# A six-stage decoder on eight cores: four score banks, scores as quads of 32-row tiles, filler matmuls, and a separate hand-written order for each engine

## The chip, the cores and the metric

The kernel runs on the 8 NeuronCores of one Trainium2 chip, two sequences of the batch on each core, with no exchange between cores. Its time is the device time in microseconds (us) of the slowest core. TensorE (PE) multiplies matrices and transposes, VectorE (DVE) and ScalarE (ACT) work on tiles in SBUF and PSUM, GpSimd (POOL) does element-wise work in SBUF, and SyncE (SP) issues the DMAs.

## The reference: what is computed

A decoder of two layers is applied to x of shape (16, 128, 256). Six stages follow each other, and each ends with the layer norm of x plus the stage's result:

```python
x = _layernorm(x + _L0_attn_ref(...))    # stage 0, "self": 16 heads of 16, causal
x = _layernorm(x + _L0_xattn_ref(...))   # stage 1, "cross": 32 heads of 8, rotary, over ctx (16, 128, 128)
x = _layernorm(x + _L0_ffn_ref(...))     # stage 2, "lora": 8 experts of rank 8, top 2, gelu, 256 -> 1024 -> 256
x = _layernorm(x + _L1_attn_ref(...))    # stage 3, "latent": 16 heads, low-rank q and kv, rotary, causal
x = _layernorm(x + _L1_xattn_ref(...))   # stage 4, "cross", as stage 1 with other weights
x = _layernorm(x + _L1_ffn_ref(...))     # stage 5, "bit": ternary weights, inputs rounded to 8 bits, silu gate
```

In the attention stages every head computes `softmax(q k^T / sqrt(d)) v` with 128 queries and 128 keys, all in float32.

## The kernel before, in words

Each core holds two sequences, s0 and s1, of 128 tokens. The two sequences pass through the six stages, so there are twelve units of work: (self, s0), (self, s1), (cross, s0) and so on. All weights lie in SBUF; most are loaded in the first 48 us, some into space that an earlier stage has left.

In the attention stages four heads form a group: self and latent have 4 groups for each sequence, the two cross stages 8. The steps of group g have short names, which the order uses as well:

- **S**: the scores of four heads, [128 queries x 512], into a PSUM bank. In self and cross this is one float32 matmul with 64 contraction rows: the keys of the four heads stand side by side in `kdiag`, zero outside their head's rows (GpSimd multiplies them by a mask, step **qkT** or **kT**). A float32 matmul runs as two instructions on TensorE. Causal stages first write the mask with a bfloat16 matmul.
- **R** and **M**: VectorE takes the row maximum and subtracts it (`row_max`, `shifted`). **X**: ScalarE exponentiates. **PT**: TensorE transposes the four blocks of `probs`, and ScalarE copies them to `probsT`. **PV**: TensorE multiplies with the values, four heads in four 32-column tiles; ScalarE copies `ov_sb`. **PO**: TensorE transposes back, and VectorE divides by the row sums (a reciprocal and a multiply).
- After the last group **oT** transposes the outputs, **y** applies the output weights, and `y`, `stats`, `var`, `xn` on VectorE (with `rs` on GpSimd) form z and its layer norm. **xT**, **q**, **qT**, **kx**, **kT**, **v** prepare a cross unit.

PSUM has eight banks. Before, two hold scores (`s_bank`), two the transposed probabilities (`pT_bank`), two the products (`pv_bank`), one (`front`) is shared by the projections of the next unit and one (`back`) by oT, y and the weight products **prep0** to **prep5** of the latent stage. S of group g waits until M of group g-2 has read its bank.

The order of work is one list of step names, `SCHEDULE`, one line for each unit, in which `>` means the other, next unit and `<` the one before. `walk` goes through the list once for each engine, and every engine issues its part of each step in that one common order. There is no planner; every wait is on a semaphore whose count `Phase.at` computes.

Other steps that are named below: **ternary0** to **ternary8** are nine passes of VectorE over 128x2048 weights (L1083, L1085, L1087) that make the ternary weights of the last stage, after **wsum** has summed their magnitudes (**wabs** on ScalarE); **H** and **D** are the hidden layer of lora; **ru** its routing; **Q0** to **Q3** the queries of latent; **GV**, **gate**, **value**, **hidden**, **hscale**, **round**, **hT** the bit stage. **warm** are eleven matmuls on ones while the first weights load.

## Time and profile before

| | |
|---|---|
| Median of 3 runs (lowest, highest) | 258.61 us (257.84, 264.21) |
| The profiled execution's own time | 257.71 us |
| Its span, slowest core (core 6), and all cores | 255.6 us, 251.2 to 255.6 |
| Mean granted TensorE clock of the cores | 0.940 to 0.965 of full |
| Busy share PE, DVE, ACT, POOL | 84%, 68%, 47%, 27% |
| DMA | 17.43 MB, nearly all before 48 us and near 96 to 104 us |

The span is the time from a core's first to its last instruction. Busy shares are means over stages with different limits. Times below are counted from the start of core 6's span. A unit's stages overlap those of the next unit, because the order mixes them.

### The profile page before, as it was taken

The page shows a single profiled execution, that of the slowest core. Times are in us where ns is not written, and L with a number is a line of the kernel's source. Part 1 is how long each engine was busy: PE and PEld are TensorE (multiplying, and loading weights), DVE is VectorE, ACT ScalarE, POOL GpSimd, SP SyncE. Part 2 cuts the span into 40 slices and gives each one's busy share as a digit, 9 for nine tenths or more (in the row PEclk, how much of TensorE's full clock was granted, in tenths as well). Part 3 has the DMA queues.
Part 4 walks back from the last instruction along what each step waited for, and adds up shares of the span by engine and source line. Part 5 has one row for each costly group of instructions (what it writes and reads, how often), then busy time and mean ns, then how long its engine had stood idle before and what let it go on. Part 6 is the DMA issues. An engine that isn't in the chain of part 4 may idle for free.

```text
span 255.6 us, 4323 instructions; the slowest of 8 cores (251.2 to 255.6 us)
## 1 busy us (share of the span) xinstructions
PE 215.6 (84%) x1448; PEld 145.3 (57%) x1448; DVE 174.2 (68%) x450; ACT 120.5 (47%) x289; POOL 68.4 (27%) x91
## 2 busy tenths in 40 slices
PE   8489997898999899888898899989898899683662
PEld 8134454465645458767786789878574355351131
DVE  0296465685668862684488665797898857769983
ACT  2045444347665574676323253334345465644450
POOL 3044017216201000501473033465317300012111
PEclk9999997999999999999999999999999979979555
DMA  5689999200040019300000000000005000000001
GB/s 97 185 188 320 329 277 319 95 0 0 3 164 0 4 67 268 162 0 3 0 1 4 0 0 3 0 3 0 0 0 190 0 0 3 0 0 3 1 0 41
DMA packets 9365, 17.43 MB, mean 68 GB/s; under 512 B 4256, under 2 KB 6560, under 8 KB 8320
## 3 DMA queue, kind: packets, MB, share of 16 engines
q1 hardware_dynamic: 9344, 17.16, 22.4%
q8 instruction: 12, 0.20, 0.3%
q14 instruction: 9, 0.07, 0.1%
HBM read 16.89 MB, written 0.26 MB: 67 GB/s over the span
## 4 chain that ended last, share of the span: by engine, by line
PE 53%; DVE 23%; issue 9%; ACT 6%; POOL 5%; DMA 3%; SPq 0%; POOLq 0%; DVEq 0%; ACTq 0%
PE bank L555 10%; PE bank L564 7%; PE bank L588 6%; DVE row_max L1058 3%; PE bank L728 3%; PE bank L520 3%; PE bank L524 3%; DVE shifted L1066 3%; DMA w_self<-in_self_qkv 3%; PE bank L633 2%; PE bank L693 2%; POOL kdiag L1359 2%; PE bank L463 2%; DVE xs L1130 2%; PE bank L583 2%
## 5 line engine op out<-in xcount | busy, mean ns | idle before, releaser
L1058 DVE TENSOR_REDUCE row_max<-bank 128x4 f32<-128x512 f32 x48 | 32.8, 684 | 12.0 <-PE bank L555 10.6
L841 ACT ACTIVATE probs<-shifted 128x512 f32<-128x512 f32 x48 | 30.3, 632 | 20.1 <-DVE shifted L1066 19.4
L1066 DVE TENSOR_TENSOR shifted<-bank,row_max 128x512 f32<-128x512 f32 x48 | 33.2, 691 | 4.2
L850 ACT COPY probsT<-bank 128x256 f32<-128x256 f32 x96 | 30.7, 370 | 5.4 <-PE bank L564 5.0
L564 PE MATMUL bank<-ident,probs 128*128 128x128 f32 x192 | 32.5, 294 | 0.0
L555 PE MATMUL bank<-kdiag,qkT 64*128 64x512 f32 x80 | 30.8, 640 | 0.8 <-DVE shifted L1066 0.6
L1374 POOL TENSOR_TENSOR rs<-var,minus_half 128x1 f32<-128x1 f32 x12 | 6.6, 548 | 88.5 <-DVE var L1126 88.5
L564 PEld LDWEIGHTS bank<-ident,probs 128*128 128x128 f32 x192 | 22.1, 148 | 9.1 <-issue 7.1
L858 ACT COPY ov_sb<-bank 128x128 f32<-128x128 f32 x40 | 10.6, 265 | 25.3 <-PE bank L588 24.6
L588 PE MATMUL bank<-probsT,v_cross 128*32 128x128 f32 x256 | 17.0, 300 | 5.9 <-ACT probsT L850 5.1
L1359 POOL TENSOR_TENSOR kdiag<-qkT,cross_mask 128x512 f32<-128x512 f32 x16 | 17.2, 1106 | 3.2 <-ACT qkT L809 3.2
L1101 DVE RECIPROCAL rec<-bank 128x4 f32<-128x4 f32 x48 | 8.5, 176 | 13.7 <-PE bank L595 12.6
L588 PEld LDWEIGHTS bank<-probsT,v_cross 128*32 128x32 f32 x256 | 7.6, 112 | 13.1 <-issue 7.0
L1391 POOL TENSOR_TENSOR kdiag<-kdiag 128x512 f32<-128x512 f32 x8 | 10.6, 1324 | 14.4 <-DVE kdiag L1053 7.3
L555 PEld LDWEIGHTS bank<-kdiag,qkT 64*128 64x128 f32 x80 | 8.6, 184 | 8.1 <-issue 4.6
L1103 DVE TENSOR_TENSOR o_sb<-bank,rec 128x32 f32<-128x32 f32 (+2 forms) x48 | 11.3, 235 | 1.7
L595 PE MATMUL bank<-ident,ov_sb 128*128 128x128 f32 x40 | 12.2, 305 | 0.0
L1345 POOL TENSOR_TENSOR qk<-rot_a,rot_b 128x256 f32<-128x256 f32 x4 | 3.8, 952 | 25.3 <-DVE rot_b L1016 25.3
L595 PEld LDWEIGHTS bank<-ident,ov_sb 128*128 128x128 f32 x40 | 5.9, 148 | 7.6 <-issue 6.1
L1130 DVE TENSOR_SCALAR xs<-z,mv,rs 128x256 f32<-128x256 f32 x12 | 7.0, 586 | 4.6 <-POOL rs L1374 4.6
L520 PE MATMUL bank<-qcT,w_cat 128*128 128x128 f32 x64 | 8.8, 281 | 1.4 <-issue 0.9
L693 PE MATMUL bank<-xT,w_lora_w 128*128 128x128 f32 x64 | 9.8, 275 | 0.0
(206 smaller groups left out, 427.0 us busy)
## 6 DMA issues: line engine op xcount, KB each, us to landing
raw<-in_lat_o SPq DMA_DIRECT2D x1, 2048.0 KB, 19.1
w_lora_w<-in_lora_w SPq DMA_DIRECT2D x1, 1280.0 KB, 21.2
raw<-in_lat_kv SPq DMA_DIRECT2D x1, 1024.0 KB, 9.6
w_lora_w<-in_lat_q SPq DMA_DIRECT2D x1, 1024.0 KB, 12.4
w_lora_w<-in_lora_w SPq DMA_DIRECT2D x1, 1024.0 KB, 5.8
raw<-in_bit_gate SPq DMA_DIRECT2D x1, 1024.0 KB, 6.9
raw<-in_bit_val SPq DMA_DIRECT2D x1, 1024.0 KB, 12.3
raw<-in_bit_out SPq DMA_DIRECT2D x1, 1024.0 KB, 14.3
```

The costliest lines, as they stand in the source:

```text
L520: mm = pe.matmul(front[:, j * T:(j + 1) * T], w_cat[:, HG * g + j, 0:128], qcT[:, s, :], start=True, stop=True)
L555: mm = pe.matmul(sbank[:, :], qkT[rows, s, g * 2 // ph.groups, :], keys.rearrange("p h t -> p (h t)"), start=not ph.causal, stop=True)
L564: mm = pe.transpose(pT_bank[j // 2][:, j % 2 * T:(j % 2 + 1) * T], probs[:, g % 2, j, :], ident[:, :])
L588: mm = pe.matmul(pv_bank[g % 2][OVW * j:OVW * (j + 1), 0:T], v[:, s, h * step:h * step + OVW], probsT[:, g % 2, j, :], start=True, stop=True)
L595: pe.transpose(pv_bank[g % 2][:, T:2 * T], ov_sb[:, g % 2, :], ident[:, :]).then_inc(sem["po_ps"], 1)
L693: pe.matmul(bank[q][:, f * T:(f + 1) * T], w["lora_w1"][:, c, cols], xT[:, s, c, :], start=(f == 0 and c == 0), stop=False, skip_group_che ...
L841: nc.scalar.activation(probs[:, g % 2, :, :], shifted[:, g % 2, :, :], ACT.Exp, scale=float(ph.scale)).then_inc(sem["p_exp"], 1)
L850: nc.scalar.copy(probsT[:, g % 2, 2 * j:2 * j + 2, :].rearrange("p h t -> p (h t)"), pT_bank[j][:, 0:2 * T]).then_inc(sem["pT_sb"], 1)
L1058: V.tensor_reduce(row_max[:, g % 2, :], s_bank[g % 2][:, :].rearrange("p (h t) -> p h t", h=HG), AX_X, ALU.max).then_inc(sem["row_max"], 1)
L1066: V.tensor_tensor(shifted[:, g % 2, :, :], s_bank[g % 2][:, :].rearrange("p (h t) -> p h t", h=HG), bc(row_max[:, g % 2, :], 2, T), ALU.su ...
L1130: V.tensor_scalar(xs[:, (ph.index + 1) % 2, s, :], z[:, s, :], mv[:, s, 0:1], rs[:, s, :], ALU.subtract, ALU.mult).then_inc(sem["xn_ready" ...
L1359: P.tensor_tensor(kdiag[:, s, HG * g:HG * (g + 1), :], bc(qkT[:, s, 2 + chunk, :], 1, HG), bc(mask, 2, T), ALU.mult).then_inc(sem["k_diag" ...
```

## The change: what it does

1. **Banks.** `pT_bank` is gone. Scores use a ring of four banks, `s_bank = bank[0:4]`; the transposes of group g are written back into the bank that held its scores, and one copy of 128x512 takes them to `probsT` (before: two copies of 128x256). S therefore waits for the copy of the transposes.
2. **Quads.** In self and cross, S of g = 0 and g = 4 computes four groups at once: four matmuls, each with 32 contraction rows, in the four 32-row strips of the array and into four banks. The columns of the weights are reordered so that each strip holds the heads of one group. In self each strip's scores are made in two halves of 256 columns. The GpSimd products with the mask fall from four of 128x512 to two for a cross sequence, and from two of 128x512 to two of 128x256 for a self sequence.
3. **Fillers.** `fill` issues three 128x128 matmuls on ones into `back`. There are 3 in each of the two units of the second cross stage, 5 in (bit, s0) and 6 in (bit, s1); `warm` has 15 matmuls instead of 11.
4. **Order.** `ORDER` has its own twelve lines for each engine, and `walk` takes the engine's name.
5. Two waits for weights of latent count one transfer more.

```diff
-START = ("warm0 xT warm1 qk qkT angles v S0 S1 R0 M0 sines >xT X0 R1 M1 >qk")
-SCHEDULE = [
...
+ORDER = {
+    "PE": [
...
+        "fill0 fill1 fill2 hT0 fill3 hT1 fill4 y",
+        "xqT GV0 GV1 GV2 GV3 fill0 fill1 fill2 fill3 fill4 fill5 hT0 hT1 y",
...
-def walk(phases, steps):
-
-    for ph, s, name in order_of(phases):
+def walk(phases, steps, engine):
+
+    for ph, s, name in order_of(phases, engine):
...
-        s_bank, pT_bank, pv_bank = bank[0:2], bank[2:4], bank[4:6]
+        s_bank, pv_bank = bank[0:4], bank[4:6]
...
-                    for _ in range((6, 5)[k]):
+                    for _ in range((6, 9)[k]):
+                        pe.matmul(back[:, 0:128], ones[:, :], ones[:, :], start=True, stop=True)
+
+                def fill(s, k, ph=ph):
+
+                    pe.wait_ge(sem["z_ready"], ph.at("z_ready", s, -1))
+                    for _ in range(3):
                         pe.matmul(back[:, 0:128], ones[:, :], ones[:, :], start=True, stop=True)
...
-                    if ph.at("s_sub", s, g - 2) > 0:
-                        pe.wait_ge(sem["s_sub"], ph.at("s_sub", s, g - 2))
...
+                    chunk = g // HG
+                    if ph.at("pT_sb", s, g - 1) > 0:
+                        pe.wait_ge(sem["pT_sb"], ph.at("pT_sb", s, g - 1))
+                    pe.wait_ge(sem["qkT_sb"], ph.at("qkT_sb", s))
+                    if ph.kind == "self":
...
+                        for r in range(HG):
+                            pe.matmul(s_bank[r][:, :], identb[:, :], causal[:, :, :].rearrange("p h t -> p (h t)"),
+                                      start=True, stop=False)
+                        for c in range(2):
+                            pe.wait_ge(sem["k_diag"], ph.at("k_diag", s, c))
+                            for r in range(HG):
+                                rows = slice(32 * r, 32 * r + 32)
+                                mm = pe.matmul(s_bank[r][:, 2 * T * c:2 * T * (c + 1)], qkT[rows, s, c, :],
+                                               kdiag[rows, s, 2 * c:2 * c + 2, :].rearrange("p h t -> p (h t)"),
+                                               start=False, stop=(c == 1))
...
+                        pe.wait_ge(sem["k_diag"], ph.at("k_diag", s, chunk))
+                        for r in range(HG):
+                            rows = slice(32 * r, 32 * r + 32)
+                            keys = kdiag[rows, s, HG * chunk:HG * (chunk + 1), :]
+                            pe.matmul(s_bank[r][:, :], qkT[rows, s, chunk, :], keys.rearrange("p h t -> p (h t)"),
+                                      start=True, stop=True).then_inc(sem["s_ps"], 1)
...
-                        mm = pe.transpose(pT_bank[j // 2][:, j % 2 * T:(j % 2 + 1) * T], probs[:, g % 2, j, :],
-                                          ident[:, :])
-                        if j % 2:
-                            mm.then_inc(sem["pT_ps"], 1)
+                        mm = pe.transpose(s_bank[g % HG][:, j * T:(j + 1) * T], probs[:, g % 2, j, :], ident[:, :])
+                    mm.then_inc(sem["pT_ps"], 1)
...
-                    for j in range(2):
-                        act.wait_ge(sem["pT_ps"], ph.at("pT_ps", s, 2 * g + j))
-                        nc.scalar.copy(probsT[:, g % 2, 2 * j:2 * j + 2, :].rearrange("p h t -> p (h t)"),
-                                       pT_bank[j][:, 0:2 * T]).then_inc(sem["pT_sb"], 1)
+                    act.wait_ge(sem["pT_ps"], ph.at("pT_ps", s, g))
+                    nc.scalar.copy(probsT[:, g % 2, :, :].rearrange("p h t -> p (h t)"),
+                                   s_bank[g % HG][:, :]).then_inc(sem["pT_sb"], 1)
```

The first place is TensorE at the handover from self to the first cross stage. Before, the tail of (self, s1) stood mixed with the preparation of (cross, s0): L433 is xT, L467 q, L474 qT, L555 S, L564 PT, L588 PV, L595 PO.

```order
L433 MATMUL bank6<-ident,xs 128x128 x2
L595 MATMUL bank4<-ident,ov_sb 128x128
L588 MATMUL bank5<-probsT,v_self 32x128 x4
L564 MATMUL bank2<-ident,probs 128x128 x2
L564 MATMUL bank3<-ident,probs 128x128 x2
L467 MATMUL bank6<-w_cross0_q,xT 128x256 x2
L595 MATMUL bank5<-ident,ov_sb 128x128
```

In the changed order the same place reads as follows. L655 is oT and L677 y of (self, s1); L690 are prep0 and prep1, L695 prep2; L524, L488, L461, L501, L508 are kT, v, xT, q, qT of (cross, s0), and L604 is its first quad of scores.

```order
L655 MATMUL bank7<-ident,o_sb 128x128 x2
L677 MATMUL bank7<-w_self,oT 128x256 x2
L690 MATMUL bank7<-raw,w_lora_w1 128x64 x8
L524 MATMUL bank6<-ident,qk 128x128 x2
L690 MATMUL bank7<-raw,w_lora_w1 128x64 x8
L488 MATMUL bank6<-w_cross0_kv,ctxT 128x256
L461 MATMUL bank6<-ident,xs 128x128 x2
L695 MATMUL bank7<-raw 64x256 x4
L501 MATMUL bank6<-w_cross0_q,xT 128x256 x2
L508 MATMUL bank6<-ident,qk 128x128 x2
L604 MATMUL bank0<-kdiag,qkT 128x512
```

What moved: (self, s1) is now finished before (cross, s0) is projected, and three of the six weight products of latent, which stood behind scores of the cross stage, stand between the two.

The second place is VectorE inside (cross, s1) of the second cross stage. Before, two groups follow each other and the third waits for their banks (L1058 is R, L1066 M, L1101 and L1103 the division):

```order
L1058 TENSOR_REDUCE row_max<-bank0 128x4
L1066 TENSOR_TENSOR shifted<-bank0,row_max 128x512
L1101 RECIPROCAL rec<-bank5 128x4
L1103 TENSOR_TENSOR o_sb<-bank5,rec 128x32
L1058 TENSOR_REDUCE row_max<-bank1 128x4
L1066 TENSOR_TENSOR shifted<-bank1,row_max 128x512
```

With the change four groups of one quad follow each other (L1100 is R, L1108 M; L1259 to L1279 belong to the rounding of the next unit's input):

```order
L1100 TENSOR_REDUCE row_max<-bank0 128x4
L1108 TENSOR_TENSOR shifted<-bank0,row_max 128x512
L1100 TENSOR_REDUCE row_max<-bank1 128x4
L1108 TENSOR_TENSOR shifted<-bank1,row_max 128x512
L1259 TENSOR_SCALAR q1<-q1 128x1
L1261 RECIPROCAL q1<-q1 128x1
L1100 TENSOR_REDUCE row_max<-bank2 128x4
L1143 RECIPROCAL rec<-bank4 128x4
L1145 TENSOR_TENSOR o_sb<-bank4,rec 128x32
L1108 TENSOR_TENSOR shifted<-bank2,row_max 128x512
L1100 TENSOR_REDUCE row_max<-bank3 128x4
```

What moved: the four maxima of a quad stand together, and the divisions of older groups are spread between them.

The third place is VectorE after z of (lora, s0). Before, `xn` (L1130) followed the statistics at once. With the change it stands behind wsum (L1114 to L1118), three of the ternary passes and one product of (lora, s1) (L1238); `xn` is L1172:

```order
L1152 TENSOR_TENSOR z<-bank7,c_sb 128x256
L1114 TENSOR_SCALAR gamma<-bank5 128x3
L1230 SCALAR_TENSOR_TENSOR c_sb<-w_lora_b2row,r1,xb 128x256
L1161 BN_STATS stat6<-z 128x6
L1125 TENSOR_SCALAR raw<-raw,gamma 128x2048
L1168 TENSOR_SCALAR var<-mv 128x1
L1127 TENSOR_SCALAR raw<-raw 128x2048
L1129 TENSOR_SCALAR w_self<-raw 128x2048
L1238 TENSOR_TENSOR qkT<-kdiag,o_sb 128x512
L1172 TENSOR_SCALAR xs<-z,mv,rs 128x256
```

What moved: all nine ternary passes are now issued in the two lora units; before, two were in (lora, s1) and seven in latent and the second cross stage.

## Rows read from the trace of the kernel before

**Rows 1.** The page's part 2: granted TensorE clock in 40 slices, tenths of full speed.

```profile
PEclk9999997999999999999999999999999979979555
```

**Rows 2.** The page's part 4, the chain of work that ended last, by engine.

```profile
PE 53%; DVE 23%; issue 9%; ACT 6%; POOL 5%; DMA 3%; SPq 0%; POOLq 0%; DVEq 0%; ACTq 0%
```

**Rows 3.** The page's part 5, one group; busy us, mean ns; idle before, releaser.

```profile
L1359 POOL TENSOR_TENSOR kdiag<-qkT,cross_mask 128x512 f32<-128x512 f32 x16 | 17.2, 1106 | 3.2 <-ACT qkT L809 3.2
```

**Rows 4.** Windows by stage: length; busy (count) of PE, PEld, DVE, ACT, POOL; clock; DMA.

```profile
103.00:130.00 27.00, 23.23 (x170) 19.79 (x168) 17.48 (x50) 15.95 (x28) 8.92 (x12) 1.00 0.07 28
...
235.00:256.00 21.00, 10.01 (x42) 4.50 (x42) 15.07 (x41) 6.53 (x11) 3.29 (x5) 0.51 0.04 13
```

**Rows 5.** Windows of a pair S (L555): length; PE and PEld (instructions under way).

```profile
210.66:210.70 0.04, 0.04 (x4) 0.00 (x0) 1.00 0.00 0
```

**Rows 6.** The same view of one PV (L588), four 32-column tiles.

```profile
216.30:216.33 0.03, 0.03 (x4) 0.03 (x6) 1.00 0.00 0
```

**Rows 7.** Timeline of TensorE, second cross stage: start, length, engine, line, tiles, count.

```profile
214.98 1.13 PE L555 MATMUL bank<-kdiag,qkT 64*128 64x512 f32 x4
...
219.80 1.13 PE L555 MATMUL bank<-kdiag,qkT 64*128 64x512 f32 x4
```

**Rows 8.** Timeline of VectorE between those two pairs.

```profile
216.14 0.69 DVE L1058 TENSOR_REDUCE row_max<-bank 128x4 f32<-128x512 f32 x1 [0.84 <-PE bank L555]
...
217.54 0.17 DVE L1101 RECIPROCAL rec<-bank 128x4 f32<-128x4 f32 x1
...
217.85 0.68 DVE L1058 TENSOR_REDUCE row_max<-bank 128x4 f32<-128x512 f32 x1
```

**Rows 9.** Timeline: an exponential, four transposes, a copy of 128x512 by ScalarE.

```profile
217.66 0.63 ACT L841 ACTIVATE probs<-shifted 128x512 f32<-128x512 f32 x1 [0.60 <-DVE shifted L1066]
...
214.39 0.66 PE L564 MATMUL bank<-ident,probs 128*128 128x128 f32 x4
...
183.81 0.58 ACT L863 COPY oT<-bank 128x512 f32<-128x512 f32 x1 [2.14 <-PE bank L611]
```

**Rows 10.** Timeline of VectorE at the marks of the prediction, in order of time.

```profile
41.61 0.69 DVE L1066 TENSOR_TENSOR shifted<-bank,row_max 128x512 f32<-128x512 f32 x1
...
48.93 0.69 DVE L1058 TENSOR_REDUCE row_max<-bank 128x4 f32<-128x512 f32 x1 [0.84 <-PE bank L555]
...
90.67 0.69 DVE L1066 TENSOR_TENSOR shifted<-bank,row_max 128x512 f32<-128x512 f32 x1
...
100.71 0.42 DVE L1115 TENSOR_TENSOR z<-bank,xb 128x256 f32<-128x256 f32 x1 [4.08 <-PE bank L633]
...
143.98 0.42 DVE L1110 TENSOR_TENSOR z<-bank,c_sb 128x256 f32<-128x256 f32 x1 [1.39 <-PE bank L618]
...
183.22 0.69 DVE L1058 TENSOR_REDUCE row_max<-bank 128x4 f32<-128x512 f32 x1 [0.41 <-PE bank L555]
...
223.47 0.69 DVE L1066 TENSOR_TENSOR shifted<-bank,row_max 128x512 f32<-128x512 f32 x1
...
231.87 0.41 DVE L1115 TENSOR_TENSOR z<-bank,xb 128x256 f32<-128x256 f32 x1
```

**Rows 11.** The chain in order of time, at prep0: start, length, what.

```profile
53.67 1.93 PE bank L646 x16
```

**Rows 12.** Timeline of VectorE: a ternary pass alone, and beside work of GpSimd.

```profile
138.11 1.29 DVE L1083 TENSOR_SCALAR raw<-raw,gamma 128x2048 f32<-128x2048 f32 x1
...
168.86 1.63 DVE L1083 TENSOR_SCALAR raw<-raw,gamma 128x2048 f32<-128x2048 f32 x1
```

**Rows 13.** Timeline of VectorE: z and xn of (lora, s0).

```profile
114.14 0.42 DVE L1110 TENSOR_TENSOR z<-bank,c_sb 128x256 f32<-128x256 f32 x1 [0.43 <-PE bank L618]
...
116.16 0.41 DVE L1130 TENSOR_SCALAR xs<-z,mv,rs 128x256 f32<-128x256 f32 x1 [0.66 <-POOL rs L1374]
```

**Rows 14.** Timeline of TensorE: six warm matmuls as twelve instructions; eight of Q.

```profile
0.99 2.93 PE L442 MATMUL bank<-ones 128*128 128x128 f32 x12 [0.99 <-POOL ones L1307]
...
126.80 1.08 PE L520 MATMUL bank<-qcT,w_cat 128*128 128x128 f32 x8
```

More of the change, by code:

```diff
@@ L71, in at, with order_of @@
         return self.base[name] + per * s + (per if k is None else k + 1)
-START = ("warm0 xT warm1 qk qkT angles v S0 S1 R0 M0 sines >xT X0 R1 M1 >qk")
-SCHEDULE = [
[26 rows of a table removed]
-]
-def order_of(phases):
+ORDER = {
[17 rows of a table added]
+    ],
+    "ACT": [
[14 rows of a table added]
+    ],
+    "DVE": [
[19 rows of a table added]
+    ],
+    "POOL": [
+        "qkT v >qkT >v var",
+        ">kx >kT >q var",
+        ">kx qT >q >kT var",
+        "qT var",
+        "xT D0 D1 >xT var",
+        ">down >norm >Q0 >Q1 D0 >Q2 >vl D1 >Q3 var",
+        ">down >norm >Q0 >Q1 >Q2 >>kx >Q3 >vl var",
+        ">qT >q >kT >>kx var",
+        ">qT >kT >q var",
+        ">residual >hidden0 var",
+        ">residual >hidden0 var",
+        "var",
+    ],
+}
+def order_of(phases, engine):
     units = [(ph, s) for ph in phases for s in range(NB)]
     order = []
-    for u, line in [(0, START)] + list(enumerate(SCHEDULE)):
+    for u, line in enumerate(ORDER[engine]):
         for name in line.split():
-            shift = {"<": -1, ">": 1}.get(name[0], 0)
-            ph, s = units[u + shift]
-            order.append((ph, s, name.lstrip("<>")))
-    return order
-def walk(phases, steps):
-    for ph, s, name in order_of(phases):
+            ph, s = units[u + name.count(">")]
+            order.append((ph, s, name.lstrip(">")))
+    return order
+def walk(phases, steps, engine):
+    for ph, s, name in order_of(phases, engine):
         step = steps[ph.index].get(name.rstrip("0123456789"))
@@ L543, in S @@
-                    if ph.causal:
-                        if g == 0 and s == 0 and ph.index == 0:
-                            pe.wait_ge(masks_in, 16 * len(MASK_TILES))
-                        pe.matmul(sbank[:, :], identb[:, :], causal[:, :, :].rearrange("p h t -> p (h t)"),
-                                  start=True, stop=False)
-                    if ph.kind == "latent":
-                        for j in range(HG):
-                            mm = pe.matmul(sbank[:, j * T:(j + 1) * T], qT[s][:, HG * g + j, :], kT[:, s, :],
-                                           start=False, stop=(j == HG - 1))
-                    else:
-                        rows = slice(g % 2 * 64, g % 2 * 64 + 64)
-                        keys = kdiag[rows, s, HG * (g // 2):HG * (g // 2 + 1), :]
-                        mm = pe.matmul(sbank[:, :], qkT[rows, s, g * 2 // ph.groups, :],
-                                       keys.rearrange("p h t -> p (h t)"), start=not ph.causal, stop=True)
@@ L1327, in residual @@
                     if s == 0:
-                        pool.wait_ge(weights_in[ph.index], weight_count[ph.index])
+                        pool.wait_ge(weights_in[ph.index], weight_count[ph.index] + (16 if ph.kind == "latent" else 0))
                     pool.wait_ge(*x_ready(ph, s))
```

92 lines of the change are left out of this document (51 added, 41 removed), and 73 rows, old and new, of tables (ORDER, SCHEDULE).

## The prediction

> **What bounds the kernel now.** I read the chain of waits first [rows 2]: TensorE holds 53% of it, VectorE 23%. TensorE is busy for 84% of the span, but its order is strict, so much of the chain is TensorE working on what stands next while VectorE has nothing to reduce. In the middle it does bind: from 103 to 130 us it works 23.2 of 27 us [rows 4]. In the last 21 us it works 10.0 us, VectorE 15.1, and the granted clock is 0.51 [rows 1, 4]: a chain through every engine, TensorE at the lower of its two levels (1.2 of 2.4 GHz). In the cross stages the bound is a loop of two groups. From one pair of scores to the next pass 219.80 - 214.98 = 4.82 us [rows 7]: scores 1.13, R and M of a group 217.54 - 216.14 = 1.40, one division 217.85 - 217.54 = 0.31 [rows 8], again R and M and the division, and what is left waits, because scores need their bank free. So 2.41 us a group.
>
> **The quad.** A pair of 64-row scores is four instructions in 1.13 us [rows 7]. The fine windows show two under way, and four only around the change from the first two to the second [rows 5], so both strips work abreast. PV puts four 32-column tiles abreast [rows 6]. I take it that four 32-row strips do the same: 1.13 us for four groups. The bounds are 1.13 (all abreast) and 2.26 (two and two); I take the lower, since [rows 6] shows four tiles at once. TensorE is relieved of 1.13 us in each of 8 cross quads, and in each self unit of about 3.2 us (four masks and two half-width waves, 2.3 us, for 5.5), together 15 us. This is no gain by itself: the loop is not bound by scores.
> The row shows no price for four row tiles. The Trainium skill, "TensorE: Matmul & The Clock Gate", Part 3, gives four 32-row tiles of 512 columns as 3.07 times as fast as one after another, not 4. By that a quad would take 1.38 us, and the eight quads would put 2 us on the sum; no row here can show it.
>
> **The ring's price.** S now waits for the copy of the transposes of the last group, not for its M. Behind the last M of a quad stand X 0.63, PT 0.66, one copy of 128x512 0.58 [rows 9], S 1.13 and 0.3 us of hand-overs: 3.3 us in which VectorE has only divisions. A quad thus takes 4 x 1.40 + 3.3 = 8.9 us, and what else VectorE must do inside it, against 4 x 2.41 = 9.6. The merged copy saves ScalarE less than 0.1 us a group, hidden behind TensorE.
> For one cross stage (two sequences, four quads, three gaps): 4 x 5.6 + 3 x 3.3 = 32.3, and inside the R/M runs four divisions or rotations or norms, 4.2 in the first stage, 4.8 in the second: 36.5 and 37.1 us from the first maximum to the end of the last shift. Before: 91.36 - 48.93 = 42.4 and 224.16 - 183.22 = 40.9 [rows 10]. That is 5.9 and 3.8 us less.
>
> **Self.** Its first maxima stay where VectorE is free; the sine table now loads after a copy, 1.4 us later, hidden. The second sequence's quad is ready near 30.0 us: behind it stand four R/M pairs, a division and z, 6.5, so its last shift ends at 36.6 instead of 42.3 [rows 10]. The half-size products of GpSimd (1.11 us each at full size [rows 3]) start the scores 0.5 us sooner, which VectorE's angle work covers. The four warm matmuls more end before the weights land.
>
> **The handover self to cross loses it again.** In the new order (self, s1) ends first: from the last shift to z 5.9 us (X, PT, copy, PV, copy, PO, division, oT, copy, y in a row), so z at 42.5. Then TensorE issues, all in a row, prep0 1.9 us [rows 11], kT, prep1 (which waits for a copy, 0.6), v, xT, prep2 1.0, q; then (the short steps by their groups on the page) rotation 0.9, the addition on GpSimd 0.7, qT, a copy 0.4 and the quad 1.1: 11.8 us. The first maximum of cross comes at 54.3, not 48.93: 5.4 later. The 4.7 us of prep are no longer between the scores, but there they would now lie under VectorE. Cross ends its last shift at 54.3 + 36.5 = 90.8 (before 91.36), and the routing, which stands behind it now, brings z of (cross, s1) to 100.9, as before [rows 10].
>
> **Lora and latent.** TensorE's work is unchanged but for fewer gaps. The nine ternary passes (three kinds of 1.3 us, 12 us in all) move here. Between z and `xn` of (lora, s0), 2.0 us apart before [rows 13], stand now wsum, three passes and a product: 7.9 us. TensorE has both H of s1 (5.4 us) meanwhile; then it waits for the chain of down. I count 3 us late at z of (lora, s1): 147 for 143.98. One S more is then already done, and TensorE's own gaps in latent take the rest: the first maximum of the second cross stage is at 183.7 (before 183.22), with a quad ready instead of a pair.
> A ternary pass takes 1.29 us alone and 1.63 beside GpSimd [rows 12], so nine of them could cost 3 us of VectorE, with GpSimd's Q additions on the chain; I take none and keep 3 for the range. The Trainium skill, "SBUF — State Buffer", section "Who interferes with whom", makes the port that the two engines share an exclusive lock for the whole instruction. By that each Q addition (1.26 us) that meets a pass would wait for all of it, up to 1.3 us; the row's 0.34 is less than a whole wait.
>
> **Second cross stage and the end.** Last shift ends at 183.7 + 37.1 = 220.8 (before 224.16). From there the end took 31.4 us. VectorE's list for s0 is now ahead of z (hscale, round), TensorE's fillers and xqT follow; z comes 8.1 us after the shift instead of 7.7, but hscale of s0 is done. The gates of s1 run with TensorE at its upper level if the fillers keep it: eight GV matmuls 3.6 us at the lower level, half of that above; the second hT and y likewise 0.9 less. VectorE's own chain is the same. I take 1.9 us: 29.5, end at 250.3. The fillers before the last hT are 18 matmuls, 36 instructions: at 1.08/8 = 0.13 us [rows 14] 4.9 us, at 2.93/12 = 0.24 us 8.8 us. They start when GV is done, near 238, and hT is wanted near 243. So they just fit at the upper level; at the lower they cost 4 to 5 us.
>
> **Sum.** Marks, before and after: 42.3/36.6, 48.9/54.3, 91.4/90.8, 100.7/100.9, 144.0/147, 183.2/183.7, 224.2/220.8, end 255.6/250.3. So 5.3 us less than the profiled execution's 257.7, 252.4; the median stands 0.9 above that execution, which gives 253.3. I take 253, 2% under the median. About 2% (5.2 us) is also what a measurement of this kernel tells from no change.
>
> **Rivals.**
> (a) *The handovers cost less than I charge.* If the 5.4 us at self to cross do not appear, 248; if the 3 us of lora go too, 245. For it: TensorE has 15 us less to do, so its waits in 103 to 183 us can absorb more. Against: the order is strict, and the row of steps in the listing has no second branch.
> (b) *The losses are not won back.* Latent keeps the 3 us of the late ternary passes, and the passes meet GpSimd (3 us): 253 + 5 = 258. For it: [rows 12]. It is within 2%.
> (c) *Slower: the quads run two and two.* Place: every quad, between the last copy and the first maximum. Price 1.13 us for each of 8 cross quads and 2 half-width waves in self, on the gap that nothing covers: 10 to 11 us, 264. It decides as soon as a quad takes over 1.7 us (5 us in all, no gain left) and is over 2% slower from 2.4 us. Against it: [rows 6]. That would also be the case in which the change does not do what it says.
> (d) *Slower: the clock.* With 15 us less work TensorE may be granted the lower level inside the cross stages, as in the slice near 205 us now [rows 1]. PT and S in the gap would take 1.8 us longer, seven gaps, 12 us with the fillers late: 264.
>
> **How the numbers follow.** The forecast has 0.40, its own spread 248 to 258, half of it beyond 2% faster. (a) 0.27, (b) 0.18, (c) 0.06, (d) 0.09. Faster: 0.21 + 0.27 = 0.48. Within 2%: 0.19 + 0.16 = 0.35. Slower: (c), (d) and a tail of (b): 0.17. The range reaches to (a) and past (b), 244 to 261, and leaves (c) and (d) out.
>
> **What would show it.** In the changed profile: eight instructions of one quad within 1.2 us of each other, not 2.3 (c); 3.3 us from the last M of a quad to the next R; VectorE nearly idle from 43 to 54 us and the first cross maximum at 54; 36 to 37 us for each cross stage; `xn` of (lora, s0) near 122; a granted clock over 0.9 in the last 15 us (d, and the fillers). I am wrong in size if the first cross maximum stands before 50 us (a), and wrong in sign if the quads or the clock fail.

## The result

The changed kernel takes **279.53 us** (median of 4 runs, 277.23 to 281.29), the kernel before beside it 258.23 us (257.45 to 264.21). The ratio is 1.084, 95% interval 1.076 to 1.091: **8.4% slower**, where I had said 253 us, 2% faster, with 0.17 for slower. The time lies 18 us above the top of my range, and none of my rivals has the mechanism of the larger part. Some executions of any of these kernels run longer, with the cores of one half of the chip at a lower clock, and all ratios here leave them out.

The page of the changed kernel, part 2 (busy tenths in 40 slices of 7 us, the granted clock of TensorE) and part 4 (chain of waits by engine); slowest core 7, span 278.1 us:

```profile
PE   4777300978667879798787889999999897786873
DVE  0284102640175776846888689549468686878883
PEclk9999855695559979999999899999999999999995
PE 44%; SPq 15%; DVE 14%; ACT 9%; issue 8%; DMA 6%; POOL 2%; POOLq 0%; DVEq 0%; ACTq 0%
```

Three things answer to [rows 1, 2]. In the sixth and seventh slice, from 35 to 49 us, TensorE does nothing and VectorE next to nothing. From 35 to 83 us the clock is 5 or 6 in six of seven slices, where before it was 9 nearly throughout. And SP's queue, 0% of the chain before, has 15%. The last slices, 5 before, are now 9 but for the last one.

The waits of the changed kernel (engine and line, what they waited for, us in total, times, longest):

```profile
DVE row_max L1100 <- DMA w_cross_bo<-in_cross_bo: 17.5, 1, 17.5
...
PE bank L655 <- DVE o_sb L1145: 19.4, 5, 17.4
```

The first maximum of (self, s1) waits for the output bias of the **second** cross stage, four stages ahead. Everything stands behind it in VectorE's strict order, the last division of s0 among it, for which TensorE waits (17.4 us). The timelines of VectorE and of SP's queue:

```profile
28.76 0.42 DVE L1035 TENSOR_TENSOR v_self<-bank,w_self 128x256 f32<-128x256 f32 x1
46.67 0.69 DVE L1100 TENSOR_REDUCE row_max<-bank 128x4 f32<-128x512 f32 x1 [17.50 <-DMA w_cross_bo<-in_cross_bo]
```

```profile
20.78 10.01 SPq L403 DMA_DIRECT2D w_lat_kvn<-in_lat_kvn  x1
...
31.46 10.50 SPq L403 DMA_DIRECT2D w_cross_q<-in_cross_q  x1
...
42.96 0.43 SPq L403 DMA_DIRECT2D w_cross_bo<-in_cross_bo  x1
```

The bias is the last transfer of the first load. SP issues it at 42.96 us, since two issues before it took 10 us each, and it has landed by 46.6. In the kernel before the same transfer is issued at 42.85 us: the load is the same, only nothing stood waiting for it then.

The cause stands in VectorE's list of (self, s0), in one word: `sines >v >>>>>>>>xT >R0`. On VectorE the step `xT` is the function `constants`: it issues nothing, and for s0 of a stage it waits for the constants and that stage's weights. Eight `>` make it the one of unit 8, (cross1, s0). With the semaphores printed, the instruction list shows the wait on the next instruction of VectorE:

```
38 L1100 TENSOR_REDUCE row_max<-bank 128x4 [waits filled,s_ps,weights_in4,consts_in]
```

The marks on VectorE, in us (for a last shift its end, for the others their start; before is core 6, after is core 7, and the last column is core 2 of the experiment e1 below, which waits where the weights are used, and whose mean clock, 0.968, was the highest of its eight cores):

| mark | before | predicted | after | e1, core 2 |
|---|---|---|---|---|
| last shift of (self, s1) | 42.3 | 36.6 | 53.5 | 35.2 |
| z of (self, s1) | | 42.5 | 60.2 | 41.2 |
| first maximum of cross | 48.9 | 54.3 | 78.3 | 54.0 |
| last shift of cross | 91.4 | 90.8 | 114.9 | 91.1 |
| z of (cross, s1) | 100.7 | 100.9 | 124.8 | 100.9 |
| z of (lora, s1) | 144.0 | 147 | 174.3 | 147.5 |
| first maximum of cross1 | 183.2 | 183.7 | 210.7 | 184.0 |
| last shift of cross1 | 224.2 | 220.8 | 247.6 | 220.9 |
| end of the span | 255.6 | 250.3 | 278.1 | 251.1 |

So core 7 is later than predicted by 17.7 us at z of (self, s1), by 24.0 at the first cross maximum, 27.3 at z of (lora, s1) and 27.8 at the end. The wait gives the first step; two more, of 6.3 and 3.4 us, come later. The rows of after at three of these marks:

```profile
60.22 0.42 DVE L1157 TENSOR_TENSOR z<-bank,xb 128x256 f32<-128x256 f32 x1 [1.40 <-PE bank L677]
...
78.32 0.69 DVE L1100 TENSOR_REDUCE row_max<-bank 128x4 f32<-128x512 f32 x1 [3.79 <-PE bank L604]
...
174.27 0.42 DVE L1152 TENSOR_TENSOR z<-bank,c_sb 128x256 f32<-128x256 f32 x1 [0.79 <-PE bank L662]
```

### The profile page after: what moved, and what is told of

It reads as the page before. It is cut to its first block, busy times and chain, and to the rows that moved or that the text cites. A ratio compares the mean times of both kernels' runs of the same rounds, so it can differ in the third digit from the quotient of the medians.

```text
span 278.1 us, 4441 instructions; the slowest of 8 cores (269.5 to 278.1 us)
## 1 busy us (share of the span) xinstructions
PE 211.8 (76%) x1574; PEld 155.5 (56%) x1574; DVE 167.5 (60%) x450; ACT 115.4 (42%) x241; POOL 56.8 (20%) x83
## 4 chain that ended last, share of the span: by engine, by line
PE 44%; SPq 15%; DVE 14%; ACT 9%; issue 8%; DMA 6%; POOL 2%; POOLq 0%; DVEq 0%; ACTq 0%
SPq L403 10%; PE bank L611 6%; DMA raw<-in_bit_out 5%; PE bank L677 4%; PE bank L604 3%; PE bank L558 3%; PE bank L554 3%; DVE row_max L1100 3%; DVE shifted L1108 3%; PE bank L632 3%; ACT probsT L892 2%; PE bank L627 2%; ACT w_self L921 2%; PE bank L690 2%; ACT probs L884 2%
## 5 line engine op out<-in xcount | busy, mean ns | idle before, releaser
L1100 DVE TENSOR_REDUCE row_max<-bank 128x4 f32<-128x512 f32 x48 | 32.5, 683 | 28.0 <-DMA w_cross_bo<-in_cross_bo 17.5
L1108 DVE TENSOR_TENSOR shifted<-bank,row_max 128x512 f32<-128x512 f32 x48 | 32.7, 687 | 2.6
L892 ACT COPY probsT<-bank 128x512 f32<-128x512 f32 x48 | 27.7, 586 | 14.0 <-PE bank L611 13.3
L1415 POOL TENSOR_TENSOR rs<-var,minus_half 128x1 f32<-128x1 f32 x12 | 8.7, 729 | 104.3 <-DVE var L1168 104.3
L655 PE MATMUL bank<-ident,o_sb 128*128 128x128 f32 x28 | 5.7, 310 | 20.0 <-DVE o_sb L1145 19.4
L632 PE MATMUL bank<-probsT,v_cross 128*32 128x128 f32 x256 | 13.7, 292 | 3.8 <-DVE o_sb L1145 2.4
L655 PEld LDWEIGHTS bank<-ident,o_sb 128*128 128x128 f32 x28 | 3.1, 149 | 22.9 <-DVE o_sb L1145 21.6
L905 ACT COPY oT<-bank 128x256 f32<-128x256 f32 (+1 forms) x10 | 4.5, 453 | 26.7 <-PE bank L655 26.7
L639 PE MATMUL bank<-ident,ov_sb 128*128 128x128 f32 x40 | 11.8, 308 | 4.1 <-ACT ov_sb L900 4.0
L476 PE MATMUL bank<-ones 128*128 128x128 f32 x102 | 13.3, 279 | 0.9 <-DVE z L1157 0.9
L476 PEld LDWEIGHTS bank<-ones 128*128 128x128 f32 x102 | 12.2, 192 | 1.9 <-DVE z L1157 1.3
L1052 DVE TENSOR_TENSOR rot_a<-bank,cos_x 128x256 f32<-128x256 f32 x8 | 3.4, 420 | 14.7 <-PE bank L501 13.3
L604 PE MATMUL bank<-kdiag,qkT 32*128 32x512 f32 x64 | 10.1, 701 | 2.5 <-ACT probsT L892 2.0
## 6 DMA issues: line engine op xcount, KB each, us to landing
w_lora_w<-in_lora_w SPq DMA_DIRECT2D x1, 1280.0 KB, 21.1
```

The source lines that it names most:

```text
L476: pe.matmul(back[:, 0:128], ones[:, :], ones[:, :], start=True, stop=True)
L604: pe.matmul(s_bank[r][:, :], qkT[rows, s, chunk, :], keys.rearrange("p h t -> p (h t)"), start=True, stop=True).then_inc(sem["s_ps"], 1)
L632: mm = pe.matmul(pv_bank[g % 2][OVW * j:OVW * (j + 1), 0:T], v[:, s, h * step:h * step + OVW], probsT[:, g % 2, j, :], start=True, stop=True)
L639: pe.transpose(pv_bank[g % 2][:, T:2 * T], ov_sb[:, g % 2, :], ident[:, :]).then_inc(sem["po_ps"], 1)
L892: nc.scalar.copy(probsT[:, g % 2, :, :].rearrange("p h t -> p (h t)"), s_bank[g % HG][:, :]).then_inc(sem["pT_sb"], 1)
L1100: V.tensor_reduce(row_max[:, g % 2, :], s_bank[g % HG][:, :].rearrange("p (h t) -> p h t", h=HG), AX_X, ALU.max).then_inc(sem["row_max"], 1)
```

## The experiments: the wait

**e1, the word at home.** Theory W: the early wait is the loss.

```diff
-  ... PO2 sines >v >>>>>>>>xT >R0 PO3 ...        (VectorE, unit 0)
+  ... PO2 sines >v >R0 PO3 ...
-  "PV0 M3 >q PV1 ...                             (VectorE, unit 7)
+  "PV0 M3 >xT >q PV1 ...
```

> The changed kernel with one word of VectorE's order moved: the step xT of (cross1, s0), which issues nothing and only waits for the constants and the four weights of the second cross stage, goes from the list of (self, s0), ahead of the first maximum of (self, s1), to the list of (cross1, s0)'s predecessor, just before its rotation q. No instruction changes place. Theory W (the early wait is the loss): the 17.4 us that TensorE stood still from 30.3 to 47.8 us go, and with them the lower clock behind it, about 4 to 7 us (the first cross maximum comes 31.6 us after the first maximum of (self, s1), where I had counted 24.3); the first cross maximum is near 54, and the time 253 to 257. Rival D (the transfers themselves are the limit, and other work behind them stops next): 265 to 279, with a new wait for a transfer in the trace. Rival L (most of the loss lies in the later order, behind the first cross stage): over 262.

Measured: ratio 1.0125 to before (0.998 to 1.027), against 1.084. The wait is 7.1% of the time, 18 us, and VectorE waits for no transfer any more, so rival D falls. But the time, 263.4 us, is not 253 to 257: it lies where rival L put it, though L's claim, that most of the loss comes later, does not hold. What is left over my sum, 8 us, is the next question.

**e2, the wait alone in the kernel before.**

```diff
                def row_maximum(s, g, ph=ph):
+                    if (ph.index, s, g) == (0, 1, 0):
+                        dve.wait_ge(weights_in[4], weight_count[4])
```

> The kernel before with that wait alone: VectorE waits for the four weights of the second cross stage ahead of the first maximum of (self, s1), which began at 28.41 us. Theory W: VectorE stands from 28.4 until the last of the four transfers lands near 46.5; 18 us less about 3 us that VectorE waited anyway in the next 10 us, and 2 to 5 us of lower clock behind it: 273 to 279, ratio 1.06 to 1.08. Rival D (in the changed kernel something else held the engines too, the wait was only the last of several): under 268.

Only one of its five executions can be compared. It took 282.2 us, 22 to 24 more than before and above the 273 to 279 expected. There is no ratio with an interval, so it tells the sign and no more. Its slowest core, core 0 with 280.1 us, had a clock of 0.50 from 8 to 28 us and came late to the wait, of which it has 12.08 us; the other seven have 14.8 to 19.2 us of it and spans of 275.2 to 278.8.

```profile
47.28 0.69 DVE L1060 TENSOR_REDUCE row_max<-bank 128x4 f32<-128x512 f32 x1 [12.08 <-DMA w_cross_bo<-in_cross_bo]
```

**e3, the transfers earlier, the wait kept.** `load_weights(4)` stands right behind `load_weights(1)`.

> The changed kernel with its early wait kept, but the four transfers that it waits for (0.88 MB) issued right behind the weights of the first cross stage, ahead of the three large raw weights of 4 MB. Theory W: they land before 28 us, the wait ends at once, and the time is that of the run with the word moved, within 1.5 us: 253 to 257. Rival D (what arrives late is any large transfer, and the first products of weights then wait for the delayed raws): 2 to 5 us more than the run with the word moved. Rival O (the order of VectorE around the wait, not what it waits for): stays near 279.

Ratio 1.0134 (1.008 to 1.019), the same as e1 within what is resolved, though like e1 not at 253 to 257. The bias is issued at 16.02 us, and on core 6 the maximum starts 1.02 us after what stands before it, waiting for its scores and not for a transfer. Rival O, that the order around the wait costs, falls: the same order, with the wait in it, no longer costs the 18 us once the transfers come first. The large raws, now later, cost nothing that shows.

```profile
30.80 0.69 DVE L1100 TENSOR_REDUCE row_max<-bank 128x4 f32<-128x512 f32 x1 [1.02 <-PE bank L594]
```

**e4, the stall filled.** A third `warm` of 60 matmuls ahead of oT in unit 0 of TensorE.

> The changed kernel with its early wait kept, and 60 more matmuls of ones (120 instructions, some 16 us at the upper clock) in TensorE's order ahead of the transposes of oT of (self, s0), where TensorE stands still from 30.3 to 47.8 us. Theory W with a price for the clock: the 17 us of the wait stay, but the clock stays at its upper level behind it, and the time is 272 to 275 instead of 279.5. Rival N (the 7 us beyond the wait are not the clock's): no change or slower, 279 to 281.

Ratio 1.080 (1.070 to 1.091): no change, the time that rival N gave. N's reason, that the rest is not the clock's, does not follow, and e5 and e14 below contradict it. From 30 to 47 us the clock was 0.96 to 1.00, yet core 2 then had 0.50 from 62 to 84 us. The fillers did not reach the end of the stall either. On core 7 they end near 43.7 us, TensorE waits 3 us more, and the first transposes run as slowly as in after (0.69 us; 0.44 in e1):

```profile
46.72 0.69 PE L655 MATMUL bank<-ident,o_sb 128*128 128x128 f32 x2 [3.03 <-DVE o_sb L1145]
```

So e4 alone does not clear the stall of the later low clock. What does is that e1, which has no stall, shows the same low clock at the handover.

## The experiments: the clock at the handover

The windows of TensorE from 42 to 72 us in e1 (length; busy and count of PE, PEld, DVE, ACT, POOL; clock; DMA), of core 2 and of core 4, and the two cores' spans:

```profile
42.00:72.00 30.00, 22.21 (x165) 14.08 (x165) 14.67 (x38) 13.26 (x30) 5.67 (x8) 0.89 0.19 67
...
42.00:72.00 30.00, 22.89 (x114) 14.88 (x116) 9.72 (x27) 8.24 (x18) 4.72 (x6) 0.66 0.21 66
```

```profile
core 2: 251.1 us, clock 0.968
...
core 4: 261.6 us, clock 0.935
```

The same program on the same chip: core 2 (and 7) was granted 0.89 there, the six others 0.66. On core 4 the first weight product of the handover started 1.1 us later than on core 2 and ran mostly at the lower level (a clock of 0.65 from 42 to 46 us, 0.50 from 46 to 50):

```profile
41.79 1.97 PE L690 MATMUL bank<-raw,w_lora_w 128*128 128x64 f32 x16 [0.61 <-DVE z L1157]
...
42.88 3.33 PE L690 MATMUL bank<-raw,w_lora_w 128*128 128x64 f32 x16 [0.61 <-DVE z L1157]
```

What TensorE did before is the same on both: between 28.9 and 41.8 us on core 2 it has eight waits of 0.35 to 0.85 us, and core 4 has the same ones 1.1 us later, both at a clock of 1.00. Why the one falls and the other does not stays open. The price does not: from z of (self, s1) to the first cross maximum cores 2 and 7 took 12.7 us, the six others 18.0 to 19.2. Before the change TensorE was busy for 27.8 us of the same 30, now for 22 to 23.

**e5, fillers in the handover.** 31 matmuls of ones (the text below says 41, which was miscounted), in banks that nobody uses there:

```diff
-  "prep0 kT prep1 v xT prep2 q qT S0 PT0 >kx ...             (TensorE, unit 2)
+  "prep0 kT pad6 prep1 v pad6 xT prep2 q pad8 qT pad6 S0 pad9 PT0 >kx ...
```

and in the same manner five `pad` in units 0 and 1 around PT, PV and oT, and three around the last y.

> The run with the word moved (e1), and 41 matmuls of ones for TensorE between the second self quad and the first transposes of the first cross stage, put where its row shows waits: one or two in the waits of about 0.5 us, six and seven in those of 1.9 us (rotation and addition before qT) and 2.2 us (first softmax before PT). Nothing reads what they write. In e1 six of eight cores were granted 0.66 of full clock from 42 to 72 us, two 0.89; the two ended at 251.1 and 252.6 us, the others at 255.8 to 261.6. Theory C (what is left over my sum is the clock on the bubble of the handover, and the slowest of eight cores sets the time): all cores at 0.95 or more there, first cross maximum at 54 to 56 on every core, all spans 251 to 255, time 254 to 257, 2% under e1. Rival H (the low clock is the die's or the chip's and work does not hold it): as e1, 261. Rival P (the fillers delay the chain more than they give): R at 56 to 58 and over 261.

Measured: ratio **0.987** (0.981 to 0.992), 255.2 us. All eight cores have a clock of 1.00 from 42 to 72 us and 12.7 us from z to the first cross maximum, and their spans are 249.6 to 253.7 us. Core 4 again:

```profile
42.00:72.00 30.00, 25.59 (x201) 18.06 (x199) 15.34 (x40) 13.29 (x30) 5.18 (x7) 1.00 0.23 74
```

So theory C holds: of the 8 us left, 6.7 (2.6%) are the clock at the handover, which takes six cores of eight, and the slowest core is the time. This also fits the second late step of the changed kernel: core 7 took 18.1 us there, 5.4 more than the 12.7 of a core at the upper level, and 0.9 of the 6.3 us are my sum's.

The third late step has the same cause in another place. From z of (cross, s1) to z of (lora, s1) a core takes 46.6 us while its clock stays up (cores 0, 3, 5 and 6 of after, six of the eight in e1). It takes 48.2 to 49.5 us on the other four of after, whose clock was 0.91 to 0.93 from 147 to 165 us; core 7 has the 49.5. Cores 1 and 4 of e1 have 48.5 and 49.5, and four cores of e5 have 48.3 to 48.9, so e5 still pays some 2 us here. e15 below, with 12 fillers between the latent projections, has 46.6 to 47.2 on all eight.

**e14, the wait kept and the same fillers**, the missing cell.

> The changed kernel, its three early waits kept, with the fillers of e5 alone. Wait kept and clock held, the cell that is missing between the changed kernel (1.084 of before), e1 (1.012: wait gone, clock low) and e5 (0.987: wait gone, clock held). Theory A (the two losses add): 2.6% under the changed kernel, ratio 1.05 to 1.065, 271 to 275. Rival K (one stall of 17 us lowers the clock whatever the handover has, so the fillers win nothing while the wait stands): 1.075 or more.

Ratio 1.065 (1.057 to 1.073). The fillers give 1.9 points of the ratio with the wait (1.084 to 1.065) and 2.6 without it (1.0125 to 0.987): the two losses add, within the intervals, and a stall ahead does not take the fillers' gain away. From 60 to 90 us all cores had 1.00, where after had 0.66 on five of eight; from 47 to 60 us they still had 0.76 to 0.88, for which the stall before is the candidate that was not tested alone.

## The experiments: the handover's order, and the same mistake once more

**e6, the weight products later.** My sum had charged the handover 11.8 us, 4.9 of them for prep0 to prep2. e1 with:

```diff
-  "prep0 kT prep1 v xT prep2 q qT S0 PT0 >kx PV0 PT1 PT2 ...  (TensorE)
+  "kT v xT q prep0 qT S0 prep1 PT0 >kx PV0 PT1 prep2 PT2 ...
-  "prep0 kT prep1 v xT qT X0 prep2 PT0 ...                    (ScalarE)
+  "kT v xT prep0 qT X0 prep1 PT0 X1 X2 PT1 prep2 ...
```

> e1 with the three weight products of the handover moved on TensorE and ScalarE: prep0 (2.0 us) from the head of (cross0, s0) into the wait between q and qT, prep1 (2.0) into the wait between the first quad and PT, prep2 (1.1) behind the second PT. My sum charges the handover 11.8 us from z to the first maximum, of which the three take 4.9; theory S (the sum's handover term is right): z to first maximum falls from 12.8 us on the undisturbed cores to about 8.5, the waits of 1.9 and 2.2 us are filled, the clock holds better, and the time is 249 to 255. Rival G (the products cost as much where they go, since the copies to free their bank delay the chain there): first maximum earlier by 4 us, but the last shift of the stage at the same time, 258 to 262.

Ratio 1.010 (1.003 to 1.018): nothing gained. Yet the first maximum came at 49.20 us on core 5, 7.9 us after z, as theory S had it; the last shift of the stage, at 92.7, came where rival G put it, but not for G's reason. VectorE and SP's queue there:

```profile
50.60 0.68 DVE L1100 TENSOR_REDUCE row_max<-bank 128x4 f32<-128x512 f32 x1
56.74 0.15 DVE L1165 COPY spare<-stat 128x1 f32<-128x1 f32 x1 [5.46 <-issue]
```

```profile
51.85 0.33 SPq L430 DMA_DIRECT2D w_lora_w<-in_lora_w  x1
```

The 5 us went into a second early wait: `>>>xT` in VectorE's list of (self, s1) is the one of (lora, s0), which waits for `lora_w1`, and SP sends for that only when prep1 is done, 51.85 us here and 47.09 in e1, where it came early enough. The timeline names no releaser ("issue"): a wait for a transfer that SP had sent for late.

**e7**, e6 with 18 fillers:

> e6 with the fillers of e5 (those of 1.9 and 2.2 us left out, since the products stand there). Theory C and S together: every core at 0.95 or more of full clock from 42 to 72 us, first maximum near 50, 248 to 252. If the products alone already hold the clock, the same as e6 within 1 us. Rival H: as e6.

Ratio 1.003 (0.999 to 1.007), not 248 to 252 us. The expectation failed for the same reason: core 7 still waits 5.47 us at that copy, and the cores have a clock of 0.83 to 0.89 from 42 to 72 us.

**e9, all three early waits at home.** e6 with the other two words moved as well, the one of (lora, s0) and the one of (latent, s0):

```diff
-  ">q stats >R0 >M0 >R1 >>>xT var ...     +  ">q stats >R0 >M0 >R1 var ...
-  ... M7 PO3 >ru0 ...                     +  ... M7 PO3 >xT >ru0 ...
-  ... R6 M6 >>>>xT R7 M7 ...              +  ... R6 M6 R7 M7 ...
-  ">>ternary3 >>ternary4 >down ...        +  ">>ternary3 >>ternary4 >xT >down ...
```

> e6 (the word home, the three products later) with the other two early waits moved home as well: xT of (lora, s0), which waits for the lora weights, from the list of (self, s1) to just before its own ru0, and xT of (latent, s0) from the list of (cross0, s0) to just before its down. In e6 the first cross maximum came at 49.2 us, but then VectorE stood from 51.3 to 56.7 us; lora_w1 is sent for when prep1 is done, at 51.85 us there, and at 47.09 in e1. Theory W2 (that is the first mistake again, laid bare by moving prep1): the 5.5 us go, the last shift of (cross0, s1) is at 86 to 87 instead of 92.7, and the time 250 to 255, 2 to 3% under e6. Rival G (the wait covers something that stops next, the copies of the products): last shift over 90, time over 258. Rival C2: the marks move as said, but the clock falls at the handover on some cores (e6 shows 0.60 on two) and takes the gain: 255 to 259.

Ratio 0.9885 (0.979 to 0.998), 2.2% under e6. On core 3 the second maximum, at 52.02 us, is followed by the copy of L1165 at 52.62, no wait; the last shift of the stage ends at 86.9, and the span is 246.7 us. Cores 1 and 2, at clocks of 0.946 and 0.960, have 252.3 and 251.6 us: rival C2, the clock at the handover, as well.

**e10, with the 18 fillers too:**

> e9 with the fillers of e7. Theories W2 and C: every core over 0.95 of full clock from 42 to 72 us, last shift of (cross0, s1) at 86 to 87, time 248 to 251, under e5. Rival C2 would show as e10 under e9 by 3 us or more; if e9 holds its clock by itself they are the same. Rival L (a later stage absorbs it: VectorE's routing and the bit raw weights, sent for when prep5 is done and 12 to 13 us under way, bound the lora stage): first cross marks earlier by 4 to 5 us but z of (lora, s1) by less than 2.

Ratio **0.976** (0.965 to 0.987), median 251.7 us, just above the 248 to 251 expected: the fastest version so far (e5 and e9 were 1.3% and 1.2% under the kernel before). Two of its cores:

```profile
core 1: 244.9 us, clock 0.987
...
core 3: 250.6 us, clock 0.966
```

**e15, 18 more fillers** in (cross0, s0) and between the latent projections:

> e10 with six matmuls of ones before the last PV and PO of (cross0, s0), where core 3 waits 0.79 and 0.99 us, and twelve between the latent projections of s0. On that core of e10, 250.6 us long, the clock fell near 75 us and again near 124; core 1, where it did not, took 244.9. Theory C: the slowest core comes to 246 to 248 and the time to 249 to 250. Rival P (the fillers sit on the chain and cost more than the clock gives): 252 to 254.

Ratio 0.978 (0.971 to 0.985), 250.6 us: not told apart from e10. Mean clocks are 0.986 or more on every core of its profiled execution, and the stretch from z of (cross, s1) to z of (lora, s1) takes 46.6 to 47.2 us on all, where e10 has up to 48.5. The spans are 244.9 to 248.6, for 244.9 to 250.6 in e10: what the clock gives back here is too small to be told in the time.

## The experiments: single terms of the sum

**e8, e1 without the 51 fillers of the last two stages:**

> e1 without the 51 fillers of the last two stages (the change's own part). My sum gave them 1.9 us (products at the upper level in the last 20 us) against nothing: theory F: granted clock back to about 0.5 in the last 15 us, 2 to 3 us slower than e1, 263 to 265. Rival X (the fillers cost TensorE time in the second cross stage or hold up hT): equal or up to 3 us faster, 258 to 261.

Ratio 1.022 (1.010 to 1.033) against 1.0125: the intervals overlap, so the time tells little. The marks tell more: from z of (cross1, s1) to the last `xn` it is 20.7 to 21.3 us on cores 0 to 3 of e8 (mean 21.1; 20.9 on all eight), 18.9 to 19.6 on the cores of e1 (mean 19.2), and 21.2 on all of before. So the fillers are worth 1.7 to 1.9 us there, about my 1.9.

**e12, the kernel before with 27 fillers in its last stage**, 15 of them ahead of xqT and 12 around hT:

> The kernel before with 27 matmuls of ones for TensorE in its last stage: 15 in its wait of 4.85 us for xqT of s1, 9 ahead of the first hT and 3 ahead of the second. Theory F (the fillers are worth the same 1.9 to 2.3 us in either kernel, by the clock of the last products): granted clock over 0.9 from 235 us on instead of 0.51, 1.5 to 3 us less than before, ratio 0.988 to 0.994. Rival X (they hold up hT): the same or slower.

Ratio 1.001 (0.996 to 1.007): no gain. TensorE's rows of e12, core 7 (the eight GV matmuls, fillers, the first hT):

```profile
238.43 1.90 PE L759 MATMUL bank<-w_self,xqT 128*128 128x512 bf16 x8 [0.47 <-ACT xqT L912]
240.16 2.17 PE L447 MATMUL bank<-ones 128*128 128x128 f32 x18
243.99 0.40 PE L772 MATMUL bank<-identb,o_sb 128*128 128x128 bf16 x4 [1.66 <-DVE o_sb L1288]
```

GV took 1.90 us where it took 3.60 before, and so on all eight cores, though from 235 to 250 us the clock is over 0.9 on only four of them. But hT waits for VectorE and starts at 243.99, 11.46 us after its z, the same as in before (11.45). In the old order VectorE's chain covers the faster products; from z to the last `xn` the cores have 20.4 to 21.2 us (mean 20.8), 0.4 less than before. Here the clock pays only where the order lets TensorE be the one waited for.

**e11, three ternary passes behind `xn`** of (lora, s0), in e10:

> e10 with the three ternary passes of (lora, s0)'s list moved from before its xn to behind it. My sum made z of (lora, s1) 3 us late by them. Theory T (the term stands): xn of (lora, s0) comes 2 us behind its z instead of 6, and the end is 2 to 3 us earlier than e10. Rival A (TensorE has the H products of s1 meanwhile and binds there): xn earlier by 4, z of (lora, s1) and the end by less than 1 us.

Ratio 0.995 (0.991 to 1.000): 2% **slower** than e10. Neither expectation. VectorE on core 2:

```profile
113.89 0.69 DVE L1245 TENSOR_TENSOR qkT<-kdiag,o_sb 128x512 f32<-128x512 f32 x1 [3.30 <-ACT o_sb L945]
114.50 0.41 DVE L1179 TENSOR_SCALAR xs<-z,mv,rs 128x256 f32<-128x256 f32 x1
114.82 1.28 DVE L1132 TENSOR_SCALAR raw<-raw,gamma 128x2048 f32<-128x2048 f32 x1
```

`xn` came at 114.50 all the same (114.71 on core 1 of e10), because `W0` stands before it and waits 3.30 us for ScalarE. The passes had filled just that wait, and moved behind `xn` they delay the latent projection: `c_sb` at 122.66 us instead of 119.63, and the first latent maximum at 136.5 instead of 131.4. The passes explain 3 of these 5 us. TensorE waits for `c_sb`, and then its products run at the lower level:

```profile
123.14 0.66 PE L546 MATMUL bank<-ident,c_sb 128*128 128x128 f32 x2 [3.52 <-DVE c_sb L1091]
124.52 2.05 PE L561 MATMUL bank<-qcT,w_cat 128*128 128x128 f32 x8 [0.72 <-issue]
```

The eight of L561 took 1.13 us on core 1 of e10. All eight cores of e11 have a clock of 0.87 to 0.92 from 100 to 130 us, where e10 has 1.00 on six and 0.94 on two: the low clock at another place, and about 2 us of the 5.

**e13, every cross quad issued twice**, in e10:

> e10 with each of the eight cross quads issued twice, the second pass writing the same scores. My sum holds a quad's time to lie bare between the last copy and the next first maximum, in a gap that nothing covers (rival c put 9 us on eight of them). Theory U (uncovered): 8 x 1.14 us = 9.1, and so 6 to 10 us over e10, 258 to 262. Rival V (VectorE's divisions, rotations and sums fill the gap, or TensorE's work there waits anyway): under 4 us.

Ratio 1.0015 (0.998 to 1.005), 2.6% or 6.6 us over e10; the shortest core of each execution has 251.7 to 253.4 us, where it had 244.9 to 246.6. Of 9.1 us of added TensorE time about seven tenths are paid: the ring's gap is bare for the most part, theory U, though the time stays just under U's 258.

## Why the prediction was wrong, step by step

**The step that failed** is in my account of the order on VectorE: I went through what is queued behind each instruction and took the steps that emit none for nothing, so the sum says of self that its first maxima "stay where VectorE is free" and has no term for DMA. The changed list holds the wait in plain sight, and SP's queue in the trace of before issues that transfer at 42.85 us, so it could not land earlier. The sum would have been: VectorE free at 29.2, the bias there at 46.6, 17.4 us on everything behind. Worth 18 us (e1, e3).

**The second failed step** is the price of the handover. I saw that it loses the cover of the old order and put 5.4 us on it. The mark, 54.3, is met by core 2 of e1 (53.95), but by two errors that cancel: z came at 41.2 for my 42.5, and from there it took 12.7 us for my 11.8. And I priced its TensorE work at the upper clock, and looked for a lower clock (rival d) only inside the cross stages. It came in the handover itself, where the steps wait for each other: 18.0 to 19.2 us for 12.7 on six cores, 6.7 us of the time (e5), and 2 to 3 us more in the lora stage. Rival d had the clock, but not the place.

**Quads**: four abreast. After has the eight instructions of a quad in 1.14 us at the upper level, where the four of a pair of 64-row scores took 1.13 in [rows 7]:

```profile
97.36 1.14 PE L604 MATMUL bank<-kdiag,qkT 32*128 32x512 f32 x8
```

Rival c, two and two, falls. The Trainium skill, "TensorE: Matmul & The Clock Gate", Part 3, has 3.07 for four such tiles, by which I had 1.38 us; the row is 1.14, and the measurement decides. My 1.38 does not follow from a row shown: the 1.13 us of [rows 7] as one tile's time would give an estimate of 1.13 x 4 / 3.07 = 1.47 us.

**The ring's price**: from the first maximum to the end of the last shift the two cross stages took 37.1 and 37.0 us on core 2 of e1 (predicted 36.5 and 37.1, before 42.4 and 40.9). The gap between quads is 4.1 us in the first (60.6 to 64.7) and 3.4 to 3.8 in the second, not 3.3; divisions that I had inside the R and M runs stand in it, so the sum is met by two errors that cancel. That it is mostly bare, e13 shows.

**Lora**: z of (lora, s1) at 147.5, predicted 147, but not by the ternary passes that I blamed: e11 shows that they lie in a wait. The number was right, the reason wrong; what makes the stretch from z of (cross, s1) 46.6 us, for 43.3 before, stays open. Nine passes took 12.8 us on core 2 of e1 for 12.1 before: the one that met an addition of GpSimd, at 130.56, took 2.29 us for 1.29, where I had taken nothing. The third late step, 3.4 us on core 7, is 2.9 us of lower clock (e15 holds it there) and 0.5 of this.

**The end**: clock held to the last slice, as predicted; from z to the last `xn` 18.9 to 19.6 us for 21.2, so 1.6 to 2.3 us less; z comes 8.4 us after the end of the last shift, where I had 8.1. The whole end took 30.2 us on core 2 of e1, for my 29.5 and 31.4 before.

In short: the losses are the wait (18.4 us), and the clock at the handover (6.7); what the new order gives by itself is 1.3% or 3.5 us (e5, its fillers included), where I had 5.3. These three are the steps between the ratios of after, e1, e5 and before, so that they add up to the whole is no test of them; e3 and e14 are, each for one.

## What to carry to other kernels

When an order is written by hand, print it with its waits, not only its instructions: a step that issues nothing can hold an engine, and a wait for a transfer must be held against the landing time in the trace. In this kernel a chain of short waits in a row is where TensorE's clock fell on some cores and not on others, and the slowest core is the time; price such a stretch at the lower level, or fill it. Moving a pass off the "critical" place can be a loss if it stood in a wait.

## What I had not expected of the hardware

Six of eight cores had a clock of 0.66 in the same stretch of the same program, with 22 to 23 us of TensorE work in 30 on all of them, and two had 0.89: one kernel's cores then span 251.1 to 261.6 us (e1). With 21 matmuls of ones in that stretch and 25.6 us of work, all eight had 1.00 (e5). Filling most of the 17 us stall held the clock there at 0.96 to 1.00 but did not save it 15 us later (e4).
